# Forming the chunk decays on ScalarE from spread float32 rows instead of in bfloat16 matmuls

**Trace summary.** One profiled execution on the slowest core, in us unless ns is written; L12 is line 12 of the kernel. 1 busy time (PEld: TensorE's weight loads), 2 busy tenths in 40 slices (PEclk: granted clock), 3 DMA queues, 4 the chain that ended last, 5 costly groups with the idle time before them and its releaser, 6 DMA issues.

```text
span 780.3 us, 13019 instructions; the slowest of 8 cores (776.1 to 780.3 us)
## 1 busy us (share of the span) xinstructions
PE 743.1 (95%) x3730; PEld 615.5 (79%) x3730; DVE 645.8 (83%) x723; ACT 447.0 (57%) x631; POOL 594.3 (76%) x408
## 2 busy tenths in 40 slices
PE   3979899999999999999999999999999999999976
PEld 3857688788888888888888888888888888888755
DVE  5598997888798887888698887889697878887875
ACT  4555656456465565457555665467656655567543
POOL 2877676668983898668893898678894898589972
PEclk9999999999999999999999999999999999999997
DMA  7313331212320232122220242122221233022342
GB/s 211 98 65 136 119 112 58 79 55 82 108 83 28 81 120 95 59 68 89 88 82 29 81 136 84 55 82 81 82 83 37 87 121 110 29 82 81 114 136 75
DMA packets 20997, 68.30 MB, mean 88 GB/s; under 512 B 3508, under 2 KB 4020, under 8 KB 20928
## 3 DMA queue, kind: packets, MB, share of 16 engines
q1 hardware_dynamic: 19152, 65.98, 25.7%
q10 hardware_dynamic: 1776, 1.49, 0.8%
HBM read 66.96 MB, written 0.46 MB: 86 GB/s over the span
## 4 chain that ended last, share of the span: by engine, by line
PE 79%; DVE 6%; POOL 4%; issue 4%; DMA 3%; ACT 3%; ACTq 1%; DVEq 0%; POOLq 0%; SPq 0%
PE proj L1081 45%; PE bank L1061 10%; PE bank L1144 9%; PE flip L1214 6%; PE bank L1152 3%; POOL w_lo L407 2%; DMA raw<-weights 2%; PE flip L1216 2%; ACT w_hi L521 1%; DVE u L934 1%; DMA x_dt<-x 1%; PE bank L1128 1%; PE bank L1081 1%; DVE u L969 1%; PE bank L1157 1%
## 5 line engine op out<-in xcount | busy, mean ns | idle before, releaser
L407 POOL TENSOR_TENSOR w_lo<-raw,w_hi 128x512 fp32r<-128x512 f32 x231 | 341.4, 1507 | 54.7 <-ACT w_hi L521 54.6
L934 DVE SCALAR_TENSOR_TENSOR u<-proj,cv,u 128x1021 f32<-128x1021 f32 (+2 forms) x216 | 276.2, 1278 | 36.9 <-ACT u L566 22.0
L474 POOL TENSOR_TENSOR xw_lo<-xw,xw_hi 128x896 fp32r<-128x896 f32 x62 | 134.3, 2166 | 96.2 <-ACT xw_hi L617 96.2
L722 ACT ACTIVATE th<-u 128x1024 f32<-128x1024 f32 x72 | 76.2, 1058 | 156.3 <-DVE u L934 156.2
L1081 PE MATMUL proj<-xn_hi,w_lo 128*128 128x512 f32 x584 | 161.1, 398 | 4.6 <-DVE u L934 3.1
L521 ACT ACTIVATE w_hi<-raw 128x512 fp32r<-128x512 f32 x244 | 138.0, 622 | 40.3 <-DMA raw<-weights 38.6
L1081 PE MATMUL proj<-xn_hi,w_hi 128*128 128x512 f32 x584 | 156.6, 390 | 0.0
L1081 PE MATMUL proj<-xn_lo,w_hi 128*128 128x512 f32 x584 | 156.6, 390 | 0.0
L969 DVE SCALAR_TENSOR_TENSOR u<-th,u 128x1024 f32<-128x1024 f32 x72 | 131.7, 1829 | 9.2 <-ACT th L722 9.0
L1081 PEld LDWEIGHTS proj<-xn_hi,w_lo 128*128 128x128 f32 x584 | 106.7, 189 | 30.4 <-issue 10.4
L1081 PEld LDWEIGHTS proj<-xn_lo,w_hi 128*128 128x128 f32 x584 | 109.6, 188 | 23.4
(11 more groups left out here) (172 smaller groups left out, 876.2 us busy)
## 6 DMA issues: line engine op xcount, KB each, us to landing
raw<-weights SPq DMA_DIRECT2D x122, 512.0 KB, 4.0
u<-x ACTq DMA_DIRECT2D x2, 256.0 KB, 4.5
u<-x SPq DMA_DIRECT2D x2, 256.0 KB, 4.2
cum_lhs<-neg_cum_parts ACTq DMA_DIRECT2D x32, 3.0 KB
th<-x SPq DMA_DIRECT2D x1, 256.0 KB, 6.4
th<-x ACTq DMA_DIRECT2D x1, 256.0 KB, 8.1
x_dt<-x SPq DMA_DIRECT2D x1, 256.0 KB, 8.0
x_dt<-x ACTq DMA_DIRECT2D x1, 256.0 KB, 9.8
```

The costliest lines, as they stand in the source:

```text
L407: pool.tensor_tensor(w_lo[:, j % RING, :], raw[:, j % (2 * RAW_PAIRS), :], w_hi[:, j % RING, :].bitcast(F32), ALU.subtract).then_inc(lo_po ...
L474: pool.tensor_tensor(xw_lo[:, :, c:c + P], xw[:, t % 2, :].rearrange("p (z c) -> p z c", c=P), xw_hi[:, :, c:c + P].bitcast(F32), ALU.subt ...
L722: act.activation(th[:, :], u[n % 2][:, :], ACT.Tanh).then_inc(tanhed, 1)
L934: dve.scalar_tensor_tensor(out=u[n % 2][:, back:S], in0=proj[n % 2][:, 0:S - back], scalar=cv[:, 5 * n + j:5 * n + j + 1], in1=u[n % 2][:, ...
```

**Timings so far.**

| | before |
| --- | --- |
| median of 3 runs | 783.52 us (782.40 to 790.49) |
| the profiled execution, its time | 781.9 us |
| its span, slowest core (core 4) | 780.3 us |
| spans of the 8 cores | 776.1 to 780.3 us |
| mean granted TensorE clock of the cores | 0.988 to 0.993 |
| TensorE busy | 743.1 us, 95% |
| VectorE busy | 645.8 us, 83% |
| GpSimd busy | 594.3 us, 76% |
| ScalarE busy | 447.0 us, 57% |
| DMA | 68.30 MB, 88 GB/s |

**Reference program.**

```python
xn = layernorm(x)
gate, hBC, dt = split(xn @ in_proj_w.T)            # 8192, 8192 + 2*1024, 128
hBC = silu(causal_conv4(hBC)); hs, B, C = split(hBC)
A_dt = clip(softplus(dt + dt_bias), 0, 100) * -exp(A_log)
A_cum = cumsum(A_dt)                               # within a chunk of 128, for each head
L = exp(A_cum[l] - A_cum[s])                       # 128 x 128 for each head, 0 where s > l
Y_diag = einsum(C, B, L, hs * dt)                  # the chunk itself
Y_off = einsum(C, states of the chunks before, exp(A_cum))
y = Y_diag + Y_off + hs * D
g = y * silu(gate); g = g * rsqrt(mean(g * g, group) + eps) * norm_w
s = g @ out_proj_w.T
out = x + s * silu((silu(xn @ Wg.T) * (xn @ Wu.T)) @ Wd.T)
```

**Modification.** The sums of A_dt go to DRAM once as float32 (128 heads x 128 tokens), and for each group one DMA spreads the 16 rows of its heads over all 128 partitions (`cum_rows`, 1 MB in SBUF). A transpose on TensorE, once, gives the same sums as columns (`cum_col`). ScalarE forms the clamped difference of a head with one Relu whose bias is the column of that head, 4 heads of 128 columns one by one, then takes the Exp of all 512 columns as before. The 32 decay matmuls, the bfloat16 parts, their 0/1 rows and their small DMAs are gone. ScalarE does the decays of a slot right before that slot's tanh, in slots 3, 5, 6 and 8 of a group; GpSimd's product stays in the slot after.

```diff
-        (("c", g, 0), ("gate", p, 1), ("turn", p, 0), ("decay", g, 0), NO_JOB, ("decay", g, 1),
+        (("c", g, 0), ("gate", p, 1), ("turn", p, 0), NO_JOB, NO_JOB, NO_JOB,
          ("turn", p, 1), ("gate", g, 0), ("out", p, 1)),
         (("diag", p, 0), NO_JOB, NO_JOB, ("past", p, 1), ("diag", p, 1), ("out", p, 0),
-         ("decay", g, 2), ("past", g, 0), ("decay", g, 3)))
+         NO_JOB, ("past", g, 0), NO_JOB))
...
+def decays(s):
+
+    g, r = divmod(s, SG)
+    if s >= TILES:
+        return ()
+    quads = {5: (0,), 6: (1,), 8: (2, 3)} if g == 0 else {3: (0,), 5: (1,), 6: (2,), 8: (3,)}
+    return [(g, h) for h in quads.get(r, ())]
...
-        cum_rhs = [sb("cum_rhs0", [15, QUADS, QH, P], BF16), sb("cum_rhs1", [15, QUADS, QH, P], BF16)]
-        cum_lhs = [sb("cum_lhs0", [15, QUADS, P], BF16), sb("cum_lhs1", [15, QUADS, P], BF16)]
+        cum_rows = [sb("cum_rows0", [P, QUADS * QH, P]), sb("cum_rows1", [P, QUADS * QH, P])]
...
-                if kind == "decay":
-
-                    q = QUADS * g + h
+                if kind == "cols":
                     job_done(act, kind, g, h)
-                    passed(act, mixed, q - 1)
-                    act.activation(seg[q % 2][:, :], src[:, :], ACT.Relu, scale=-1.0).then_inc(read, 1)
-                    job_read(act, kind, g, h)
-                    act.activation(seg[q % 2][:, :], seg[q % 2][:, :], ACT.Exp, scale=-1.0).then_inc(exped, 1)
+                    act.activation(cum_col[:, :], src[:, 0:P], ACT.Copy).then_inc(read, 1)
...
+            def decay_quad(g, h):
+
+                q = QUADS * g + h
+                if h == 0:
+                    act.wait_ge(cum_in[g % 2], 16 * (g // 2 + 1))
+                    job_read(act, "cols", 0, 0)
+                passed(act, mixed, q - 1)
+                for j in range(QH):
+                    head = QH * h + j
+                    last = act.activation(chunk(seg[q % 2], j), cum_rows[g % 2][:, head, :], ACT.Relu, scale=-1.0,
+                                          bias=cum_col[:, QUADS * QH * g + head:QUADS * QH * g + head + 1])
+                last.then_inc(behind_set, 1)
+                act.wait_ge(behind_set, q + 1)
+                act.activation(seg[q % 2][:, :], seg[q % 2][:, :], ACT.Exp, scale=-1.0).then_inc(exped, 1)
...
-                    act.dma_start(cum_rhs[b][0:3, :, :, :].rearrange("k q j l -> k (q j) l"),
-                                  cum_dram[heads].rearrange("h k l -> k h l")).then_inc(cum_in[b], 16)
-                    for j in range(QH):
-                        act.dma_start(cum_lhs[b][3 + 3 * j:6 + 3 * j, :, :],
-                                      neg_dram[heads].rearrange("(q j) k l -> j k q l", j=QH)[j]).then_inc(cum_in[b], 16)
+                    act.wait_ge(scratch_out, 16)
+                    passed(act, behind_set, QUADS * (g - 1))
+                    act.dma_start(cum_rows[g % 2][:, :, :].rearrange("p h l -> p (h l)"),
+                                  cum_dram[g * QUADS * QH:(g + 1) * QUADS * QH].rearrange(
+                                      "h l -> (h l)").partition_broadcast(P)).then_inc(cum_in[g % 2], 16)
...
+                for g, h in decays(s):
+                    decay_quad(g, h)
                 if 1 <= s <= TILES:
                     n = s - 1
                     act.wait_ge(taps, 3 * n + 3)
                     passed(act, silued, n)
                     act.activation(th[:, :], u[n % 2][:, :], ACT.Tanh).then_inc(tanhed, 1)
...
-                if kind == "decay":
-                    pe.wait_ge(cum_in[g % 2], 16 * (1 + QH) * (g // 2 + 1))
-                    mm(dst[:, :], cum_lhs[g % 2][:, h, :], cum_rhs[g % 2][:, h, :, :].rearrange("k j l -> k (j l)"),
-                       start=True, stop=True).then_inc(done[b], 1)
+                if kind == "cols":
+                    job_read(pe, "sums", 0, 0)
+                    pe.transpose(dst[:, 0:P], cum_h[:, :], ident[:, :]).then_inc(done[b], 1)
```

More of the change, by code:

```diff
@@ L25 @@
 F32R = mybir.dt.float32r
-BF16 = mybir.dt.bfloat16
 ALU = mybir.AluOpType
@@ L83, in job @@
     steady = (
-        (("c", g, 0), ("gate", p, 1), ("turn", p, 0), ("decay", g, 0), NO_JOB, ("decay", g, 1),
+        (("c", g, 0), ("gate", p, 1), ("turn", p, 0), NO_JOB, NO_JOB, NO_JOB,
          ("turn", p, 1), ("gate", g, 0), ("out", p, 1)),
         (("diag", p, 0), NO_JOB, NO_JOB, ("past", p, 1), ("diag", p, 1), ("out", p, 0),
-         ("decay", g, 2), ("past", g, 0), ("decay", g, 3)))
+         NO_JOB, ("past", g, 0), NO_JOB))
     first = (
         {0: ("ffg", 0, 0), 1: ("ffu", 0, 0), SUMS: ("sums", 0, 0), 3: ("ffg", 1, 0), 4: ("ffu", 1, 0),
-         5: ("decay", 0, 0), 6: ("ffu", 2, 0), 8: ("decay", 0, 2)},
-        {1: ("c", 0, 0), 5: ("ffg", 2, 0), 6: ("decay", 0, 1)})
+         6: ("ffu", 2, 0)},
+        {1: ("c", 0, 0), 4: ("cols", 0, 0), 5: ("ffg", 2, 0)})
     last = (
@@ L180, in build_program @@
     out = dram("out", [P, HID], kind="ExternalOutput")
-    cum_dram = dram("cum_parts", [H, 3, P], kind="Internal", dt=BF16)
-    neg_dram = dram("neg_cum_parts", [H, 3, P], kind="Internal", dt=BF16)
+    cum_dram = dram("cum_heads", [H, P], kind="Internal")
     with ExitStack() as ctx:
@@ L218, in build_program @@
         ff_h = sb("ff_h", [P, FT * P])
-        cum_rhs = [sb("cum_rhs0", [15, QUADS, QH, P], BF16), sb("cum_rhs1", [15, QUADS, QH, P], BF16)]
-        cum_lhs = [sb("cum_lhs0", [15, QUADS, P], BF16), sb("cum_lhs1", [15, QUADS, P], BF16)]
+        cum_rows = [sb("cum_rows0", [P, QUADS * QH, P]), sb("cum_rows1", [P, QUADS * QH, P])]
         fac = sb("fac", [P, ST, H])
         e_cum = sb("e_cum", [P, H])
-        cum_h = [sb("cum_h0", [P, P]), sb("cum_h1", [P, P]), sb("cum_h2", [P, P])]
-        parts = sb("parts", [P, 3, P], BF16)
-        neg_parts = sb("neg_parts", [P, 3, P], BF16)
+        cum_h, cum_col = sb("cum_h", [P, P]), sb("cum_col", [P, P])
         ident, causal, later, ones = (sb(n, [P, P]) for n in ("ident", "causal", "later", "ones"))
@@ L257, in build_program @@
         w_in = [sem(f"w_in{r}") for r in range(RAW_PAIRS)]
-        par_in, own_in, scratch_out, rows_copied, o_out = (sem(n) for n in (
-            "par_in", "own_in", "scratch_out", "rows_copied", "o_out"))
+        par_in, own_in, scratch_out, o_out = (sem(n) for n in (
+            "par_in", "own_in", "scratch_out", "o_out"))
         cum_in = [sem("cum_in0"), sem("cum_in1")]
         filled, consts, bn, stat, var_eps, mean_set, centred, scaled, powed, normed, x_t, xh, xl, params, dt_mm, table_set, \
-            pro_act, dt_out, suffixed, behind_mm, pro_dve, part_set, cum_act, rest_set, cum_neg, fac_set = (sem(n) for n in (
+            pro_act, dt_out, suffixed, behind_mm, pro_dve, cum_act, fac_set = (sem(n) for n in (
                 "filled", "consts", "bn", "stat", "var_eps", "mean_set", "centred", "scaled", "powed", "normed", "x_t",
-                "xh", "xl", "params", "dt_mm", "table_set", "pro_act", "dt_out", "suffixed", "behind_mm", "pro_dve", "part_set",
-                "cum_act", "rest_set", "cum_neg", "fac_set"))
+                "xh", "xl", "params", "dt_mm", "table_set", "pro_act", "dt_out", "suffixed", "behind_mm", "pro_dve",
+                "cum_act", "fac_set"))
         hi_set, lo_pool, lo_dve, w_used = (sem(n) for n in ("hi_set", "lo_pool", "lo_dve", "w_used"))
@@ L276, in build_program @@
         free = [sem("free0"), sem("free1")]
-        c_tap0, c_taps, c_tanh, c_set, exped, mixed, gate_tanh, y_set, gy_set, \
+        c_tap0, c_taps, c_tanh, c_set, behind_set, exped, mixed, gate_tanh, y_set, gy_set, \
             squared, summed, ssq_set, var_set, rstd_set, g_hi_set, g_lo_set, acc_set = (sem(n) for n in (
-                "c_tap0", "c_taps", "c_tanh", "c_set", "exped", "mixed",
+                "c_tap0", "c_taps", "c_tanh", "c_set", "behind_set", "exped", "mixed",
                 "gate_tanh", "y_set", "gy_set", "squared", "summed", "ssq_set", "var_set", "rstd_set", "g_hi_set",
@@ L423, in _ @@
                                pattern=[[-1, P]], channel_multiplier=1).then_inc(consts, 1)
[L425 to L445, removed]
             split_low(POS[("in", 1)])
-            head_rows_of_quads(0)
             for s in range(SLOTS + 1):
@@ L477, in _ @@
                 if s == SUMS - 1:
-                    head_rows_of_quads(1)
-                    head_rows_of_quads(2)
                     pool.wait_ge(pro_dve, 8)
@@ L485, in _ @@
                         pool.tensor_tensor(chunk(suffix, z), behind, adt[:, z + 1, :], ALU.add).then_inc(suffixed, 1)
[L486 to L489, removed]
-                    if kind == "decay":
-                        q = QUADS * g + h
[L493 to L499, removed]
+                for g, h in decays(s - 1) if s else ():
+                    q = QUADS * g + h
+                    pool.wait_ge(exped, q + 1)
+                    pool.wait_ge(flip_out, SG * g + 1)
+                    if q >= 4:
```

(17 more changed lines are left out.)

**Outcome.** The edit saved 3.0% of the run time.

The kernel takes 760.99 us (median of 4 runs, 760.67 to 762.03), where the one before took 782.96 us beside it: a ratio of 0.9703, 95% interval 0.964 to 0.9765. Executions that a lower granted clock made clearly longer are left out of the ratios.

A forecast was written before the change was run, and what follows sets the result against it. The prediction took TensorE to bound the kernel from 90 to 700 us: 783.5 us less 12.8 us for removed products plus about 2 us for a later tanh gave 772.5 us, range 767 to 780 us.

The forecast's parts named there:

- 32 products on TensorE: Decay products removed from TensorE: each holds it for 0.40 us, so 12.8 us come off the kernel.
- later tanh: ScalarE's tanh comes up to a microsecond or two later in slots with little room; 1 to 3 us reach TensorE.
- the start: Kernel time ahead of the steady part; the prediction had no term for any gain there.
- TensorE is the bound in the steady part: From 90 to 700 us TensorE is busy almost without a break, waiting only 2.2 us for VectorE's taps.
- A product costs 0.40 us: Read around one decay product on TensorE: starts 0.63 us apart, against 0.23 us between neighbours without one; 12.8 us for 32.
- The danger that was named: Tanh late in three or four slots of every group, 0.6 us lost in each of 32: 19 us, ending near 790 us.

**Why the prediction was wrong.**

The forecast was 772.5 us: 783.5 us less 12.8 us for 32 products on TensorE, plus about 2 us for a later tanh. Measured were 760.99 us. The main cause of the gain is what the forecast counted: 32 decay products of 15 rows fewer on TensorE, 13.0 of the 22.0 us. What failed are two other terms: the start, which stood at nothing and gave 3 to 5 us, and the 2 us for the later tanh, which did not come.

- **TensorE is the bound in the steady part, and what it is spared comes off the end.** Right, and the main cause. With 32 such products put back on TensorE alone, and nobody reading them, the kernel took 774.0 us instead of 761.0 us: they are 13.0 of the 22.0 us.
- **A product costs 0.40 us, 12.8 us in all.** The total was right to 0.2 us, but by luck, as errors cancel. The 0.40 us came from one place, by three starts (0.63 us less the 0.23 us between neighbours). The intervals between slots show 0.53 us for each, as the matmul behind the small one takes longer too (0.50 us instead of 0.39 us). On the other side the four products of the first group cost nothing, since TensorE waited there anyway, and one interval in each group gave 0.11 us back. What made them dear was their 15 rows: the same product with 128 rows cost 0.22 us in bfloat16 and 0.23 us in float32r, with 15 rows 0.53 and 0.64 us.
- **The start was left out.** This is the largest step that failed. The prediction counted only the 32 products and never looked at what else leaves with the bfloat16 operands. GpSimd built their 0/1 rows with selects of 15 x 2048 in the prologue, just while VectorE computed the step sizes that TensorE waited for. On the slowest core two VectorE products took 3.02 and 2.85 us beside them, 1.21 and 1.23 us without them, and TensorE, after the idle time that came of it, ran its next matmuls at a granted clock of 0.50, the 1.2 GHz level. The first turned tile comes 4.4 us earlier now. With the selects alone put back it came 3.7 us later again, and the two runs in which every core kept its clock took 764.1 and 765.0 us; put back on top of the products and ScalarE's wait for them, they cost 4.9 us. So they are 3 to 5 us of the gain.
- **The later tanh gives about 2 us back.** Wrong: nothing of it reached TensorE. The decays of four heads (a quad: four Relus and an Exp) take 1.90 us as forecast, and ScalarE's busy time grew by 20 us. But it went into idle time ahead of the tanh. VectorE's wait for the tanh was 3.6 to 7.8 us before, over the cores, and 5.4 to 8.9 us after, and TensorE's wait for VectorE's taps fell from 2.2 to 0.9 us on the slowest core. With the products put back alone, the intervals of groups 1 to 6 were those of the kernel before to 0.02 us, but for one that was shorter; the late tanh lengthened none. VectorE's wait for its first taps fell from 17.5 to 1.9 us at the same time; that this is what made room is likely, but no run shows it apart.
- **The danger that was named.** The prediction feared 19 us, 0.6 us in each of 32 slots, from a tanh too late for VectorE to make up. Nothing of this came about. A loss of that size appeared on another path: with the same quads at the front of the next slot, ahead of the first tap, the kernel took 777.6 us, 17 us more, with no instruction added. There the first taps came late (VectorE waited 34.1 us for them), and so did the low parts that TensorE needed (8.0 us).
- **What stays open.** With products, ScalarE's wait for them and selects put back, the kernel took 778.4 us and the one before 781.6 us. The wait itself is not it: added to the kernel with the products it gave 773.5 us beside 774.0 us. By the intervals what is missing lies in group 0 (1.5 us), in groups 2 to 5 (0.4 us each), in group 7 (0.3 us) and in the start (0.5 us). Not put back were the 1.2 us of work of a quad ahead of the first tap, the split into three bfloat16 parts and the small DMAs. In group 0, 0.9 us of it lie in the last interval, and the quads at the front lengthened this interval by 0.9 us as well, so there the first of the three is likely. In groups 2 to 5 it is one interval, 8.12 to 8.15 us instead of 7.72 us, and with the quads at the front that interval stayed at 7.72 us: that work alone does not bring it back. What the rows show there is a VectorE instruction of 3.16 us instead of 1.92 us that starts just behind one of GpSimd's. Which of the three left it to start there is not known.

The 22.0 us are thus 13.0 us of products, 3 to 5 us of selects, and about 3 us that are not resolved; the rest is within the spread, as the median of the kernel before itself moved by 1.4 us between the comparisons (782.96 and 781.6 us).

**What to carry to other kernels.**

When a change takes an operand away, list everything that made it, on every engine and in the prologue too, and look which critical instruction ran beside that work: here 5.4 us of GpSimd's selects held VectorE up by 3.4 us. Price a matmul by the interval between two landmarks with and without it, not by one gap, and do not take it from the columns alone: one with 15 rows between 128-row ones cost over twice as much here as one with 128 rows (0.53 and 0.22 us). On an engine with idle time, put new work into the wait for the engine that feeds it, and keep it out of the way of what others wait for: the same 1.9 us a quad cost nothing that the intervals show in one place, and 17 us over the kernel in the other.

**What the runs showed of the hardware beyond that.**

- Changing between bfloat16 and float32r cost nothing that can be seen: a 128-row product of 512 columns took 0.22 us in one and 0.23 us in the other, between float32r neighbours. Fifteen rows instead of 128 added 0.31 and 0.41 us.
- Held up beside GpSimd's work was not only VectorE's work with two SBUF inputs, but also a tensor_scalar of 128 x 1024 with one: 4.26 us instead of 1.47 us, beside six low parts of GpSimd in a row that began 3.83 us ahead of it and took 7.54 us. Where they began 4.15 us ahead, it took 1.47 us and they took 8.98 us.
- In the steady part, too, the order of the two starts went with who was held up: a VectorE product of 128 x 1024 took 3.16 us when it started 0.05 us behind a low part of GpSimd, and 1.38 us when it started 0.26 us ahead of one.
- A DMA that spreads 8 KB over all partitions (1 MB written) landed in 6.9 us, the median of eight, and was not seen to delay anything that TensorE waited for, although the traffic rose from 68.3 to 76.3 MB.
